# A cross-attention and expert kernel: the first batch reordered, and the blanking of its expert slots moved

## What was changed

In batch 0 only. (1) The first 128 columns of the key matrix are loaded and split first, the other 384 later as a step of their own. (2) The context chunks 2 and 3 go to an area of `probs`, so that the tokens `x_in` are loaded ahead of the query, value and other key columns. (3) TensorE makes the keys of group 0, the turned tokens, the queries, the keys of group 1 and then all six value tiles; before it made three value tiles ahead of the tokens. (4) The output matrix and router loads come after the first stacking. (5) The eight blanking DMAs, before issued as three, two and three (after the first stacking of group 0, of group 1, and after the context of batch 1 was rounded), are issued together when the keys of group 3 have been stacked. The waits of `residual` stay.

```diff
@@ sync engine
-            sp.dma_start(w_tmp[0], wk_t).then_inc(w_in[0], 16)
+            sp.dma_start(w_tmp["k"][:, :, FIRST], wk_t[:, :, FIRST]).then_inc(w_in[0], 16)
             for k in range(KC):
-                sp.dma_start(ctx_raw(k), ctx_t[0, k]).then_inc(raw_in[k], 16)
-            sp.dma_start(w_tmp[1], wv_t).then_inc(w_in[1], 16)
+                sp.dma_start(ctx_raw(k, True), ctx_t[0, k]).then_inc(raw_in[k], 16)
+            sp.dma_start(x_in, x_rows(0)).then_inc(x_in_s, 16)
             sp.dma_start(cst[:], consts).then_inc(cst_in, 16)
-            sp.dma_start(w_tmp[2], wq_t).then_inc(w_in[2], 16)
-            hold(sp, ctx_lo, 3)
-            sp.dma_start(x_in, x_rows(0)).then_inc(x_in_s, 16)
-            hold(sp, w_lo, 2)
-            sp.dma_start(w_tmp[3], wo_t).then_inc(w_in[3], 16)
...
+            sp.dma_start(w_tmp["q"], wq_t).then_inc(w_in[1], 16)
+            sp.dma_start(w_tmp["k"][:, :, REST], wk_t[:, :, REST]).then_inc(w_in[2], 16)
+            sp.dma_start(w_tmp["v"], wv_t).then_inc(w_in[3], 16)
...
                 if first:
                     stack_k(b, 0)
                     stack_q(b)
+                    hold(sp, w_lo, 4)
+                    sp.dma_start(w_tmp["o"], wo_t).then_inc(w_in[4], 16)
...
@@ gpsimd
                 if not first:
                     inverse_std(var2_ready, rstd2_ready, mv2, var2, rstd2, b - 1)
-                if first:
-                    hold(pool, kst_in[0], KQ)
-                    clear(range(3))
                 if not last:
                     inverse_std(var1_ready, rstd1_ready, mv1, var1, rstd1, b + 1)
-                if first:
-                    hold(pool, kst_in[1], KQ)
-                    clear(range(3, 5))
                 if not last:
                     split_hi(b + 1)
                 if first:
-                    clear(range(5, CLEARS))
+                    hold(pool, kst_in[1], 2 * KQ)
+                    clear(range(CLEARS))
                 if not first:
                     scatter(b - 1)
@@ tensor engine, first batch
                     project_k(b, 0, 0)
+                    project_k(b, 0, 1)
+                    pe.wait_ge(cst_in, 16)
+                    for i in range(NT):
+                        pe.wait_ge(xn_ready, i + 1)
+                        if i == 0:
+                            pe.wait_ge(k_lo, 2)
+                        turn(x_in, i, turn_bank[i], xn_turned)
+                    pe.wait_ge(w_lo, 2)
+                    pe.wait_ge(xnt_lo, 2)
+                    project_q(0, 0)
+                    project_q(0, 1)
+                    pe.wait_ge(w_lo, 3)
+                    pe.wait_ge(q_lo, 2)
+                    project_k(b, 1, 0)
+                    project_k(b, 1, 1)
+                    pe.wait_ge(w_lo, 4)
+                    pe.wait_ge(k_lo, 3)
+                    project_v(b, 0)
...
```

More of the change, by code:

```diff
@@ L170, in attention_phase @@
         cst_in, router_in = sem("cst_in"), sem("router_in")
-        w_in = [sem(f"w_in{i}") for i in range(4)]
+        w_in = [sem(f"w_in{i}") for i in range(5)]
         raw_in = [sem(f"raw_in{k}") for k in range(4)]
@@ L203, in attention_phase, with ctx_raw @@
         three = ((0, 0), (0, 1), (1, 0))
-        w_order = (("k", wk_t), ("v", wv_t), ("q", wq_t), ("o", wo_t))
         def as_weights(t, dims):
             return t.rearrange(f"p {dims} -> p ({dims})")[:, 0:KC * D].rearrange("p (c d) -> p c d", d=D)
-        w_tmp = (v_sb[:, 0:4, :], as_weights(probs[:], "a b c"), as_weights(rows_all[:], "a b"),
-                 as_weights(probs[:], "a b c"))
+        w_tmp = {"k": v_sb[:, 0:4, :], "q": as_weights(rows_all[:], "a b"),
+                 "v": as_weights(probs[:], "a b c"), "o": as_weights(probs[:], "a b c")}
+        aside = probs[:].rearrange("p a b c -> p (a b c)")
+        FIRST, REST = slice(0, P), slice(P, D)
+        W_STEPS = (("k", FIRST), ("q", slice(0, D)), ("k", REST), ("v", slice(0, D)), ("o", slice(0, D)))
         K_BUF, Q_BUF = (0, 0, 1, 0), 1
-        def ctx_raw(k):
+        def ctx_raw(k, first=False):
+            if first and k >= 2:
+                return aside[:, KC * D + (k - 2) * S:KC * D + (k - 1) * S]
             return raw[:, k, :] if k < 2 else (x_in_all, x_res_all)[k - 2][:].rearrange("p i d -> p (i d)")[:, 0:S]
@@ L247, in _ @@
         def _(sp):
-            sp.dma_start(w_tmp[0], wk_t).then_inc(w_in[0], 16)
+            sp.dma_start(w_tmp["k"][:, :, FIRST], wk_t[:, :, FIRST]).then_inc(w_in[0], 16)
             for k in range(KC):
-                sp.dma_start(ctx_raw(k), ctx_t[0, k]).then_inc(raw_in[k], 16)
-            sp.dma_start(w_tmp[1], wv_t).then_inc(w_in[1], 16)
+                sp.dma_start(ctx_raw(k, True), ctx_t[0, k]).then_inc(raw_in[k], 16)
+            sp.dma_start(x_in, x_rows(0)).then_inc(x_in_s, 16)
             sp.dma_start(cst[:], consts).then_inc(cst_in, 16)
-            sp.dma_start(w_tmp[2], wq_t).then_inc(w_in[2], 16)
-            hold(sp, ctx_lo, 3)
-            sp.dma_start(x_in, x_rows(0)).then_inc(x_in_s, 16)
-            hold(sp, w_lo, 2)
-            sp.dma_start(w_tmp[3], wo_t).then_inc(w_in[3], 16)
-            sp.dma_start(sw_raw[:], w_sw).then_inc(router_in, 16)
-            sp.dma_start(bsw[:], b_sw.partition_broadcast(TP)[:, None, :].broadcast_to([TP, NT, E])).then_inc(router_in, 16)
+            sp.dma_start(w_tmp["q"], wq_t).then_inc(w_in[1], 16)
+            sp.dma_start(w_tmp["k"][:, :, REST], wk_t[:, :, REST]).then_inc(w_in[2], 16)
+            sp.dma_start(w_tmp["v"], wv_t).then_inc(w_in[3], 16)
             def stack_k(b, g, heads=range(4)):
@@ L284, in body @@
                     stack_q(b)
+                    hold(sp, w_lo, 4)
+                    sp.dma_start(w_tmp["o"], wo_t).then_inc(w_in[4], 16)
+                    sp.dma_start(sw_raw[:], w_sw).then_inc(router_in, 16)
+                    sp.dma_start(bsw[:], b_sw.partition_broadcast(TP)[:, None, :].broadcast_to([TP, NT, E])).then_inc(router_in, 16)
                 else:
@@ L327, in split_hi @@
                         after(pool, k_proj, 8 * b)
-                    nc.gpsimd.tensor_copy(ctx_hl[:, 0, k, :], ctx_raw(k)).then_inc(ctx_hi, 2 if first else 1)
+                    nc.gpsimd.tensor_copy(ctx_hl[:, 0, k, :], ctx_raw(k, first)).then_inc(ctx_hi, 2 if first else 1)
             def inverse_std(ready, done, mv, var, rstd, n):
@@ L392, in weights @@
             def weights(n):
+                name, cols = W_STEPS[n]
                 act.wait_ge(w_in[n], 16)
-                nc.scalar.copy(w_hl[w_order[n][0]][:, 0], w_tmp[n]).then_inc(w_hi, 1)
-            for n in range(3):
-                weights(n)
+                nc.scalar.copy(w_hl[name][:, 0, :, cols], w_tmp[name][:, :, cols]).then_inc(w_hi, 1)
+            weights(0)
             def k_split(b, g, h):
@@ L448, in body @@
                     k_split(b, 0, 0)
[L449 to L452, removed]
+                    k_split(b, 0, 1)
                     for i in range(NT):
                         turned(0, i, turn_bank[i], xnt_hi, xn_turned)
+                    weights(1)
+                    weights(2)
                     for i in range(2):
@@ L457, in body @@
                     weights(3)
[L458 to L463, removed]
+                    k_split(b, 1, 0)
+                    k_split(b, 1, 1)
+                    for t in range(NS):
+                        values(b, t)
+                    weights(4)
+                    act.wait_ge(w_lo, 5)
+                else:
+                    k_split(b, 0, 1)
+                    for t in (0, 1, 2):
+                        values(b, t)
+                    k_split(b, 1, 0)
+                    k_split(b, 1, 1)
+                    for t in (3, 4, 5):
+                        values(b, t)
                 for i in range(NI):
@@ L650, in place_tokens, with weights @@
                 v.tensor_tensor(xn2[:, 1, :], rows[:, 1, 0:D], rows[:, 1, D:2 * D], ALU.add).then_inc(rows_ready, 1)
-            dve.wait_ge(w_hi, 1)
-            less(w_hl["k"][:, 1], w_tmp[0], w_hl["k"][:, 0]).then_inc(w_lo, 1)
+            def weights(n):
+                name, cols = W_STEPS[n]
+                dve.wait_ge(w_hi, n + 1)
+                less(w_hl[name][:, 1, :, cols], w_tmp[name][:, :, cols], w_hl[name][:, 0, :, cols]).then_inc(w_lo, 1)
+            weights(0)
             for k in range(KC):
@@ L658, in _ @@
                     dve.wait_ge(raw_in[k], 16)
-                    v.tensor_copy(ctx_hl[:, 0, k, :], ctx_raw(k)).then_inc(first_hi, 1)
+                    v.tensor_copy(ctx_hl[:, 0, k, :], ctx_raw(k, True)).then_inc(first_hi, 1)
                     dve.wait_ge(first_hi, k + 1)
@@ L662, in _, with blank_rows @@
                     dve.wait_ge(ctx_hi, 2 * (k - 1))
[L663 to L672, removed]
+                less(ctx_hl[:, 1, k, :], ctx_raw(k, True), ctx_hl[:, 0, k, :]).then_inc(ctx_lo, 1)
+            def blank_rows():
+                dve.wait_ge(w_lo, 2)
```

(48 more changed lines are left out.)

## What the kernel has to compute

```python
q = (query @ Wq.T).reshape(B, L, H, D) * scale      # B=16, L=224, H=16, D=32
k = (key @ Wk.T).reshape(B, -1, H, D)               # 750 context rows
v = (value @ Wv.T).reshape(B, -1, H, D)
scores = jax.nn.sigmoid(jnp.einsum('blhd,bshd->bhls', q, k))
o = jnp.einsum('bhls,bshd->blhd', scores, v).reshape(B, L, E)
return o @ Wo.T
...
x = x + _L0_xattn_ref(_layernorm(x), ctx, ctx, Wq, Wk, Wv, Wo)
# experts: top-1 of 8, in order of arrival, capacity 448; a token over capacity keeps xs
buf = jnp.zeros((E, capacity + 1, D)).at[routes, pos_safe].set(xs)
h = _gelu(jnp.einsum('ecd,edf->ecf', buf, W1) + b1[:, None, :])
expert_out = jnp.einsum('ecf,efd->ecd', h, W2) + b2[:, None, :]
x = x + _L0_ffn_ref(_layernorm(x), ...)
```

## Where the time went without the edit

| | before |
|---|---|
| median of 3 runs | 1848.76 us |
| profiled execution | 1846.92 us, span 1845.1 us |
| TensorE matmul busy | 1691.9 us (92%) |
| VectorE busy | 762.9 us (41%) |
| ScalarE busy | 757.5 us (41%) |
| GpSimd busy | 235.5 us (13%) |
| DMA moved | 255.39 MB, mean 138 GB/s |
| `slots<-rows` issues | 8 of 1799.0 KB |
| `k_st<-kq_hl` issues | 768 of 93.8 KB |
| `q_st<-kq_hl` issues | 192 of 112.0 KB |

### One profiled run, no edit

The page is one execution under the profiler, slowest core; times in us unless marked ns, Lnnn a source line. Parts: engine busy times, 40 slices in busy tenths (PEclk is TensorE's granted clock), DMA queues, the critical chain, the costliest instruction groups (busy, mean ns, idle before and its releaser), DMA issues. The chain is left out here.

```text
span 1845.1 us, 32721 instructions
## 1 busy us (share of the span) xinstructions
PE 1691.9 (92%) x11760; PEld 1421.6 (77%) x11761; DVE 762.9 (41%) x1585; ACT 757.5 (41%) x1096; POOL 235.5 (13%) x251
## 2 busy tenths in 40 slices
PE   6799999999999999999999999656998997979986
PEld 5578888888888888888888888445777876868875
DVE  4123244243243343343332432356344454444587
ACT  3436346345345345355354363234232333222353
POOL 1011010110110110110110110111102021011023
PEclk9899999999999999999999999767998998999988
DMA  7884553554554554544544534176233344242362
GB/s 260 228 241 108 146 157 93 139 150 111 135 140 118 145 129 120 140 122 119 155 111 121 156 102 97 45 242 210 71 118 124 125 148 152 92 146 81 132 234 73
DMA packets 104239, 255.39 MB, mean 138 GB/s; under 512 B 25009, under 2 KB 25265, under 8 KB 103648
## 3 DMA queue, kind: packets, MB, share of 16 engines
q1 hardware_dynamic: 91232, 223.29, 42.7%
q0 software_dynamic: 12928, 30.90, 5.4%
HBM read 127.47 MB, written 44.15 MB: 93 GB/s over the span
## 5 line engine op out<-in xcount | busy, mean ns | idle before, releaser
L434 ACT ACTIVATE probs<-ps_scores 125x896 f32<-125x896 f32 x384 | 347.1, 919 | 165.4 <-PE ps_scores L818 164.3
L1247 PE MATMUL ps_h<-xs_hl,w_hl 128*128 128x448 f32 (+2 forms) x1536 | 290.9, 349 | 61.0 <-issue 50.7
L1247 PEld LDWEIGHTS ps_h<-xs_hl,w_hl 128*128 128x128 f32 x1536 | 267.4, 205 | 88.6 <-issue 59.0
L1262 PE MATMUL ps_y<-w_hl,hid_hl 128*112 128x512 f32 x1056 | 264.6, 402 | 7.5 <-DVE hid_hl L1164 7.4
L818 PE MATMUL ps_scores<-q_st,k_st 96*125 96x224 f32 x1536 | 240.2, 285 | 26.6 <-DMA k_st<-kq_hl 13.6
L818 PEld LDWEIGHTS ps_scores<-q_st,k_st 96*125 96x125 f32 x1536 | 206.9, 191 | 73.4 <-issue 39.5
L1262 PEld LDWEIGHTS ps_y<-w_hl,hid_hl 128*112 128x112 f32 x1056 | 185.0, 178 | 64.3 <-DVE hid_hl L1164 6.5
L1164 DVE TENSOR_TENSOR w_hl<-w_raw,w_hl 128x1024 fp32r<-128x1024 f32 x128 | 153.7, 1242 | 150.5 <-ACT w_hl L1125 144.1
L1136 ACT ACTIVATE hid<-ps_h,b1s 128x448 f32<-128x448 f32 x128 | 81.1, 635 | 189.7 <-PE ps_h L1247 178.9
L1125 ACT CAST w_hl<-w_raw 128x1024 fp32r<-128x1024 f32 x64 | 67.1, 1048 | 189.8 <-PE ps_y L1262 189.8
L774 PE MATMUL ps_a<-ctx_hl,wk_hl 128*128 128x376 f32 x576 | 121.3, 342 | 12.7 <-DVE ctx_hl L499 12.6
(11 more groups left out here) (170 smaller groups left out, 1985.4 us busy)
## 6 DMA issues: line engine op xcount, KB each, us to landing
k_st<-kq_hl SPq DMA_DIRECT2D x768, 93.8 KB, 2.2
w_raw<-w SPq DMA_DIRECT2D x128, 512.0 KB, 4.4
q_st<-kq_hl SPq DMA_DIRECT2D x192, 112.0 KB
slots<-rows POOLq DMA_DIRECT2D x8, 1799.0 KB
ctx_raw<-ctx_t SPq DMA_DIRECT2D x32, 375.0 KB, 4.4
res<-slots SPq DMA_DIRECT2D x8, 903.0 KB, 8.4
x_in<-x SPq DMA_DIRECT2D x16, 448.0 KB, 3.8
x_res<-x SPq DMA_DIRECT2D x16, 448.0 KB, 3.5
```

The source lines that it names most:

```text
L434: nc.scalar.activation(probs[0:SP, i % PB].rearrange("p (a h) l -> p a (h l)", a=2), ps_s[0:SP, i % 2, :, 0:2 * L], ACT.Sigmoid).then_inc( ...
L1247: last = mm(ps_h[:, f % 4, 0:n_slots], w1_hl[:, c % 2, a, k, m * P:(m + 1) * P], xs_hl[:, d, k, 0:n_slots], start=(k == 0 and n == 0), sto ...
L1262: last = mm(ps_y[0:TP, i, :], hid_hl[:, f % 4, a, i * TP:(i + 1) * TP], w2_hl[:, c % 2, d, m, :], start=(f == 0 and n == 0), stop=(f == FT ...
```

## Timing with the edit

The edit cost 2.0% of the run time.

The changed kernel takes 1881.43 us (median of 4 runs, 1879.29 to 1889.28), beside 1846.99 us before (4 runs, 1841.73 to 1848.82). The ratio is 1.0199, with a 95% interval from 1.0162 to 1.0236: slower by about 34 us. The profiled execution took 1879.29 us, span 1877.4 us.

A forecast was written before the change was run, and what follows sets the result against it. TensorE bounds the whole span, but waits in the first 124 us, where alone the change acts. Winning 17 us, then losing 30 to the new wait, nets +13 us: 1861 us, 8 in 10 between 1850 and 1871.

The forecast's parts named there:

- the earlier path of batch 0: Batch 0 up to the first value product of batch 1: that product starts near 104 instead of 120.50, winning 16 to 17 us.
- the residual waits for the late block: Batch 0's residual waits for all eight blanking DMAs; batch 1's second value product starts near 137, not 123.93, TensorE idle about 30 us.
- The work behind that product: After batch 1's second value product: the same work as before, with perhaps a lower granted clock behind the long idle stretch.
- group 2 began: Batch 0: the keys of group 2 arrive in time, so group 2 begins near 73 us instead of 89.94.
- the stretch from there to the first value product: From group 2 of batch 0 to the first value product of batch 1: 30.6 us, taken from the trace before.
- the landing of the last blanking DMA: End of the eight blanking DMAs: the last lands near 136 us.
- When the block starts: Batch 0: all eight blanking DMAs start when group 3 is stacked, near 83 us.
- the 7.2 us that were booked to the scores: Batch 0: with fewer bytes before the first keys and queries stacked under value products, scores start near 51 instead of 58.20.
- The stretch from the first scores to group 2: Batch 0: scores start near 51 us and group 2 begins near 73, a stretch of 22 us.
- How long the block takes: Blanking 14.4 MB plus about 2.9 MB of queries, keys and tokens: 17.3 MB at 324 GB/s take 53 us.
- an agreement with 324 GB/s: The three late blanking DMAs before, from 98.28 to 123.18 with 5.4 MB and 2 MB of others, were said to agree.

## Looking back

### Why the prediction was wrong

**The main cause.** The changed kernel took 1881.43 us, 34 us more than before (ratio 1.0199), because all eight blanking DMAs (14.7 MB) are issued as one block late in batch 0. They leave from 90.44 us on and the last one has landed at 155.3 us. Batch 1's value products wait for them through the residual: TensorE stands still for 43.63 us, and its second value product starts at 156.03 us instead of 123.93. With the block put into the old kernel, and nothing else changed, the kernel took 1872.95 us (ratio 1.0144, 1.0102 to 1.0185) with the same wait at 40.91 us; with the new order and the blanking in its old three, two and three, it took 1853.51 us (ratio 1.0015, 0.9991 to 1.0040), no measurable difference. So the block carries most of the loss, 24.2 of the 32.1 us by which that product is late. The other 8 us come only with both parts together: under the new order the block leaves 5.5 us later than in the old one and takes 2.4 us longer.

**Direction and mechanism: right.** The prediction said that the earlier path of batch 0 would be won, and then lost again where the residual waits for the late block. The trace shows it: the first value product of batch 1 comes 11.1 us earlier, the second 32.1 us later. The work behind that product takes 1721 us in both traces, as was said. The win was smaller than the 16 to 17 us that were booked: group 2 began at 80.92 us, not 73, while the stretch from there to the first value product took 28.5 us, not 30.6. In the trace before, that stretch began at a granted clock of 0.78, behind a wait of 9.32 us; in the changed kernel the clock was 1.00.

**Size: wrong, in two terms.** The prediction had 1861 us, with 1871 as its upper bound. It put the landing of the last blanking DMA at 136 us; it came 19 us later, at 155 us.

- *When the block starts: 83 us said, 90.44 measured (7.4 us).* The prediction had the first scores start near 51 us, since fewer bytes stand ahead of the first keys. They did start early at the top: the first key product began at 6.82 us instead of 12.62. But more waits followed: 1.9 us for the splits of the other context chunks, 4.8 us for the split of the query matrix, which ScalarE and VectorE now do late, and the granted clock was 0.72 between 20 and 32 us (0.86 before). The scores started at 55.15 us. With the block alone in the old order they started at 54.18 us. So of the 7.2 us that were booked to the scores (58.20 to 51) 3.1 came, and moving the blanking away from the stacking of the queries gives 4.0 without the new order, which adds nothing to it. A second part was not foreseen: the changed kernel splits the output matrix ahead of the first sigmoid, which costs 2.8 us, and behind that wait the granted clock was 0.83 between 60 and 70 us. The stretch from the first scores to group 2 took 25.8 us where 22 were said (21.5 with the block alone in the old order).
- *How long the block takes: 53 us said, 64.9 measured (11.9 us).* The prediction took 17.3 MB at the rate of one full window of ten microseconds, 324 GB/s at a DMA share of 1.01. The bytes were nearly right: 17.74 MB moved between 90.44 and 155.3 us, 14.74 of them blanking (1799 KB are 1.84 MB) and 3.0 other traffic. The rate was not: 292 GB/s up to 145 us, and then 172 GB/s, while the block's last 0.94 MB took 10 us. The mean is 274 GB/s. The better price was in the old trace: its three late blanking DMAs took 123.18 - 98.28 = 24.9 us, 8.3 us each, and eight of them at that price are 66 us. The prediction read this same pair of rows as an agreement with 324 GB/s, with 5.4 MB and 2 MB of others. But 7.4 MB at 324 GB/s are 22.8 us, not 24.9; the trace has 7.02 MB in that stretch, a mean of 281 GB/s, with the same slow end (222 GB/s after 115 us).

The sum by the measured terms is right: block issued at 90.44, plus 64.9 us, plus 0.7 us to the product, is 156.0 us, and 156.03 - 123.93 = 32.1 us.

**The wait for the shared tile: only the first of two.** The prediction named the residual's wait as what holds TensorE, which is true of this kernel. But with a tile of its own for the blanking, so that the residual waits for nothing, the kernel took 1872.50 us (ratio 1.0145, 1.0100 to 1.0191): TensorE stopped five products later for 29.25 us, because the copies that stack batch 1's queries and keys were slowed by the block, 30.01 us for eleven of the twelve query copies. With the block moved behind that stacking as well it took 1868.30 us (ratio 1.0111, 1.0075 to 1.0146), and TensorE waited 23.13 us for the next key group. So with a tile of its own, at both places tried, the block cost time through the stacking that ran beside it.

The Trainium skill, "DMA: Bandwidth & Descriptors", section "Issuing engines are not separate DMA queues", says that DMAs issued from the scalar, sync and gpsimd engines run on the same 16 DMA engines and interleave. The traces agree: twelve query copies from the sync engine take 8.66 us to issue without blanking from GpSimd beside them and 32.12 us with it. The same page, section "Anatomy of one DMA — SWDGE (gpsimd) path", fits a DMA's time as 2.0 us plus its bytes over 436e3 per us; by it 14.74 MB would be about 36 us, an estimate. Here the block landed 64.9 us after its first issue, beside 3.0 MB of other traffic, and 62.4 us after it with the block alone in the old order; the measurement decides.

### What to carry to other kernels

Bulk traffic that looks movable has two edges: who may not write its source or destination until it has landed, and which small transfers run beside it. Before it is gathered into one block, count from its new start to its landing at the price per piece that the trace shows over a whole flight in this very neighbourhood (8.3 us for a piece of 1.8 MB here), not at the rate of one full window. That price moves with the place: the eight pieces took 64.9 us in the changed kernel and 55 us where they were issued 28 us later. When a wait is removed, look for the next one beneath it; here three different waits took turns on the same traffic: 43.63 us for the shared tile, 29.25 us for a key buffer once the tile was its own, and 23.13 us for the next keys once the block came later.

### What was not expected of the hardware

The issue of small copies on the sync queue is itself slowed by GpSimd's traffic: a query copy of 112 KB takes 0.72 us to issue alone (8.66 us for twelve) and 2.68 us beside the block (32.12 us for twelve), so everything behind it in that queue comes late too, keys and next inputs. And a block of blanking ends slowly: in the changed kernel the rate fell from 301 to 236 GB/s and the DMA share from 1.00 to 0.79 while the block still had to land; its last 0.94 of 14.74 MB took 10 us. What makes the end slow was not tried and stays open, and so does why the block issued at 118.57 us moved 332 GB/s over 50 us, with the DMA share at 1.00 as in the 301 GB/s above.
